# Index and adapter loads moved between queues at the start of a fused LoRA and FFN kernel

### Which function is being tuned?

```python
def lora_add(base, inp, A, B):
    Ab, Bb = A[layer_idx][lora_indices], B[layer_idx][lora_indices]
    t = einsum('bri,bni->bnr', Ab, inp)
    return base + einsum('bor,bnr->bno', Bb, t) * 0.5
gate = lora_add(x @ W_gate.T, x, A_gate, B_gate)      # x: 32 x 32 x 512, F = 1376
up   = lora_add(x @ W_up.T,   x, A_up,   B_up)
act  = silu(gate) * up
down = lora_add(act @ W_down.T, act, A_down, B_down)  # 512 columns
hits = softmax(down @ centroids.T / 0.1) > 0.01
dense = down @ weight.T + bias
out = x + where(any(hits, 1)[:, None] & any(hits, 0)[assignments][None, :], dense, 0)
```

### Which lines change?

- The two index loads leave SyncE's queue and become the first instructions of ScalarE, the replicated one first.
- SyncE issues block 0's adapter loads after the second up chunk instead of after the fourth.
- Block 1's adapter loads leave GpSimd: ScalarE issues one after each of its splits of weight chunks 2 to 5 (gate 2, gate 3, up 0, up 1). They now count on `ld_a[1]`.
- VectorE makes the row numbers before its splits of gate chunks 2 and 3, not after them.
- GpSimd's first gather waits for the row numbers and for up chunk 1 to have landed.

```diff
--- before.py
+++ after.py
@@ -163,7 +163,6 @@
     last_logits = sem("last_logits")
     y_half = sem("y_half")
     ones_ready = sem("ones_ready")
-    ld_a_first = sem("ld_a_first")
     down_half = sem("down_half")
     onehot_ready, max_done, shifted, exp_done, sum_done, hits_ready, query_ready = (sem(n) for n in (
         "onehot_ready", "max_done", "shifted", "exp_done", "sum_done", "hits_ready", "query_ready"))
@@ -272,13 +271,13 @@
         load_w0(sp, 0, 0)
         load_w0(sp, 0, 1)
         load_x(0, 1, 1)
-        sp.dma_start(idx_sb[0:1, :], idx.rearrange("(a n) -> a n", a=1)).then_inc(ld_idx, 16)
         for c in range(2, HC):
             load_w0(sp, 0, c)
-        sp.dma_start(idx_rep[:, :], idx_rows).then_inc(ld_idx_rep, 16)
-        for c in range(HC):
+        for c in range(2):
             load_w0(sp, 1, c)
         load_a(0, 0, 0)
+        for c in range(2, HC):
+            load_w0(sp, 1, c)
         for c in range(HC):
             load_w(1, c)
         sp.wait_ge(ld_w[1][HC - 2], 16)
@@ -343,10 +342,8 @@
         pool.wait_ge(consts, 4)
         pool.affine_select(out=own_batch[:, :, :, :], in_=own_batch[:, :, :, :], compare_op=ALU.is_ge, fill=0.0,
                            base=SEQ - 1, pattern=[[0, 2], [SEQ, BPB], [0, 2 * RANK]], channel_multiplier=-1).then_inc(consts, 1)
-        pool.wait_ge(ld_idx, 16)
-        for b in range(BPB):
-            load_adapter(pool, 1, 1, b, ld_a_first)
         pool.wait_ge(rows_ready, 2)
+        pool.wait_ge(ld_w[0][HC + 1], 16)
 
 
 
@@ -426,7 +423,11 @@
             split_x_hi(0, 0, first=True)
             split_w_hi(0, 0, 2)
             split_x_hi(0, 1, first=True)
-            split_w_hi(0, 2, 2 * HC)
+            act.wait_ge(ld_idx, 16)
+            for b in range(BPB):
+                split_w_hi(0, 2 + b, 3 + b)
+                load_adapter(act, 1, 1, b, ld_a[1])
+            split_w_hi(0, 2 + BPB, 2 * HC)
             split_b_hi(0, 0, first=True)
             split_w_hi(1, 0, 1)
             copy_tT(0)
@@ -520,6 +521,8 @@
             act.wait_ge(d_group, 3 * n + 3)
             at_group_hi(n + 1, 2)
 
+        act.dma_start(idx_rep[:, :], idx_rows).then_inc(ld_idx_rep, 16)
+        act.dma_start(idx_sb[0:1, :], idx.rearrange("(a n) -> a n", a=1)).then_inc(ld_idx, 16)
         act.wait_ge(consts, 5)
         act.activation(warm[:, :], ident[:, 0:1], ACT.Silu)
         pair(0, first=True)
@@ -631,9 +634,8 @@
             split_x_lo(0, 0)
             split_w_lo(0, 0, 2)
             split_x_lo(0, 1)
-            split_w_lo(0, 2, HC)
             adapter_rows()
-            split_w_lo(0, HC, 2 * HC)
+            split_w_lo(0, 2, 2 * HC)
             dve.wait_ge(consts, 5)
             split_b_lo(0, 0)
             adapters_in(0)
@@ -813,12 +815,7 @@
         def adapters_in(i):
             for v in range(2):
                 pe.wait_ge(ld_x[v], 16 * i + 16)
-                if v == 0:
-                    pe.wait_ge(ld_a[0], 16 * BPB * (i + 1))
-                elif isinstance(i, int) and i == 0:
-                    pe.wait_ge(ld_a_first, 16 * BPB)
-                else:
-                    pe.wait_ge(ld_a[1], 16 * BPB * i)
+                pe.wait_ge(ld_a[v], 16 * BPB * (i + 1))
                 for c in range(HC):
                     last = pe.matmul(bank[6][:, v * P:(v + 1) * P], x_raw[:, v, c, :], a_raw[:, v, :, c, :],
                                      start=(c == 0), stop=(c == HC - 1))
```

### Where does the old version spend its time?

How to read it: one execution, slowest core, us unless ns; L and a number is a source line. 1 busy time by engine, 2 the same in 40 slices (tenths; PEclk the granted TensorE clock), 3 DMA queues, 4 the chain that set the end, 5 groups by cost and what they waited for, 6 DMA issues and landing times.

```text
span 286.9 us, 4934 instructions
## 1 busy us (share of the span) xinstructions
PE 271.1 (94%) x1743; PEld 243.3 (85%) x1743; DVE 116.7 (41%) x224; ACT 106.1 (37%) x204; POOL 34.9 (12%) x43
## 2 busy tenths in 40 slices
PE   5984999999999999999999999999999999999990
PEld 5763779887889887798878899999999999999980
DVE  1806912412121503024126277453526254354666
ACT  4606804422123313044235297451423415150334
POOL 2502002000002100020000010322111120302000
PEclk9997899999999999999999999999999999999997
DMA  6879402224004126621301430523032120202007
GB/s 201 292 312 330 134 10 75 74 78 119 3 1 148 55 87 222 226 69 78 101 0 18 183 105 8 144 62 125 11 115 73 50 98 25 73 0 75 2 0 292
DMA packets 22064, 29.22 MB, mean 102 GB/s; under 512 B 2242, under 2 KB 14018, under 8 KB 22050
## 3 DMA queue, kind: packets, MB, share of 16 engines
q1 hardware_dynamic: 19810, 21.05, 22.9%
q0 software_dynamic: 2240, 8.00, 8.1%
HBM read 26.94 MB, written 2.10 MB: 101 GB/s over the span
## 4 chain that ended last, share of the span: by engine, by line
PE 88%; DMA 4%; ACT 2%; issue 1%; DVE 1%; POOLq 1%; SPq 1%; POOL 0%; ACTq 0%; DVEq 0%
PE bank L838 39%; PE bank L929 24%; PE bank L957 8%; PE bank L855 7%; PE bank L810 3%; DMA b_raw<-b_gu,pair_rows 3%; PE bank L823 2%; PE bank L944 1%; DMA idx_sb<-idx 1%; PE bank L951 1%; ACT bank L571 1%; PE bank L832 1%; POOLq L239 1%; PE bank L1034 0%; DVE b_split L236 0%
## 5 line engine op out<-in xcount | busy, mean ns | idle before, releaser
L838 PE MATMUL bank<-w_split,x_split 128*128 128x512 f32 (+1 forms) x576 | 129.4, 377 | 1.8 <-ACT w_split L233 1.7
L838 PEld LDWEIGHTS bank<-w_split,x_split 128*128 128x128 f32 x576 | 101.9, 189 | 20.5 <-issue 5.0
L929 PE MATMUL bank<-w_split,b_split 128*128 128x288 f32 (+1 forms) x336 | 49.4, 298 | 0.0
L929 PEld LDWEIGHTS bank<-w_split,b_split 128*128 128x128 f32 (+1 forms) x336 | 45.2, 189 | 0.0
L628 DVE TENSOR_TENSOR act_stage<-act_stage,bank 128x512 f32<-128x512 f32 (+1 forms) x24 | 14.1, 628 | 66.0 <-PE bank L855 54.4
L422 ACT ACTIVATE act_T<-bank 128x512 f32<-128x512 f32 (+5 forms) x32 | 13.9, 461 | 46.1 <-PE bank L810 46.1
L929 PE MATMUL bank<-w_split,at_first 128*128 128x288 f32 x192 | 26.9, 296 | 0.0
L416 ACT ACTIVATE act_stage<-bank 128x512 f32<-128x512 f32 (+1 forms) x24 | 12.0, 550 | 40.3 <-PE bank L855 40.3
L929 PEld LDWEIGHTS bank<-w_split,at_first 128*128 128x128 f32 x192 | 25.8, 188 | 0.2 <-issue 0.2
L360 POOL DMA_INDIRECT b_raw<-b_gu,pair_rows x12 | 11.6, 969 | 113.5 <-DVE b_split L236 104.1
L957 PE MATMUL bank<-w_split,b_split 128*128 128x288 f32 x168 | 24.2, 297 | 0.0
(11 more groups left out here) (85 smaller groups left out, 227.1 us busy)
## 6 DMA issues: line engine op xcount, KB each, us to landing
x_raw<-xT SPq DMA_DIRECT2D x8, 256.0 KB, 2.8
act_T<-wgu SPq DMA_DIRECT2D x8, 256.0 KB, 5.3
act_T<-wgu SPq DMA_DIRECT2D x4, 512.0 KB, 7.8
wd_raw<-wdT SPq DMA_DIRECT2D x2, 1024.0 KB, 8.3
act_T<-x_tok SPq DMA_DIRECT2D x8, 256.0 KB, 2.8
out<-act_T SPq DMA_DIRECT2D x8, 256.0 KB, 2.2
a_raw<-a_gu SPq DMA_DIRECT2D x28, 64.0 KB, 1.8
act_T<-wgu SPq DMA_DIRECT2D x4, 352.0 KB, 5.5
```

Of the source, the lines that this page charges most:

```text
L838: last = pe.matmul(acc(j, gu, u), x_part(u, xs, c), w_part(j, c, ws, gu), start=(c == 0 and (xs, ws) == (0, 0)), stop=False)
L929: last = pe.matmul(bank[2 * q + half][:, 0:HALF], at_part(as_, k, k + 1)[0:r, :], wd_split[0:r, k, ws, wd_cols(q, half)], start=(k == 0 an ...
```

### How long did it take before?

| | |
|---|---|
| time, median of 3 runs | 288.77 us (288.54 to 289.53) |
| the profiled execution | 288.59 us, its span 286.9 us |
| TensorE matmul busy | 271.1 us (94%) |
| VectorE, ScalarE, GpSimd busy | 116.7, 106.1, 34.9 us |
| DMA traffic | 29.22 MB, mean 102 GB/s |
| share of the closing chain | PE 88%, DMA 4%, ACT 2% |

### What was predicted before the run?

The first gather of B was taken to hold TensorE at the start: 3.1 us from earlier transposes plus about half of the clock's 2 us, 4.1 us, less 0.3 us for ScalarE's issues, net 3.8 us: 285.0 us, range 282.8 to 287.6.

### What happened to the run time?

Faster: a run takes 1.1% less time than it did.

The kernel after takes 285.89 us (median of 4 runs, 285.54 to 286.93), the kernel before 289.15 us beside it (288.54 to 290.54): 3.26 us less, a ratio of 0.9887 with a 95% interval of 0.9841 to 0.9932. The forecast was 285.0 us, within 282.8 to 287.6.

The account below looks back on a forecast made before the run.

Parts of the forecast that it names:

- The path: At the kernel's start, TensorE's 4.61 us idle ahead of the four transposes is set by the first gather of B.
- The gather's start: GpSimd's first gather of B starts at 10.7 us, set by up chunk 1, 1.3 us sooner.
- The gather's own time: First gather of B takes 7.5 us, lands at 18.2 us; transposes begin at about 22 us, 3.1 us won.
- The clock: TensorE's slow clock after the stop: idling of some 1.5 us instead of 4.6 returns about half of 2 us.
- ScalarE's four issues: Four added issues on ScalarE use up the slack among its splits; 0.3 us charged for TensorE's waiting.
- the forecast's rival: Up chunks 2 and 3 over a microsecond late, gather no sooner, TensorE idles in several places: 290 us; chance slower 0.06.

### Why was the prediction right, and where a term was off?

The kernel went from 289.15 to 285.89 us, 3.26 us, where 3.8 were forecast. The direction and the path hold. That the size came so near is in part luck, as three terms of the sum are off to opposite sides: the gather was to bring 3.1 us and brought 1.68, the clock was to give back about 1 us and gave back 1.77, and 0.3 us were charged that nothing cost.

- **The path.** Said: TensorE's 4.61 us stop at 20.5 us is set by the first gather of B (GpSimd's load of the adapter rows for the first step), and the transposes follow its landing by a fixed 3.75 us. That held: landing 21.34 and transposes 25.09 us before, 19.67 and 23.41 us after, 3.75 and 3.74 us apart.
- **The gather's start.** Said: 10.7 us, set by up chunk 1 (the second 256 KB load of the up weights), because GpSimd no longer issues four adapter loads first. Measured: 10.59 us. With the adapter loads moved to ScalarE and nothing else changed, the gather landed at 19.41 us and the kernel took 287.15 us (ratio 0.9939, 0.9915 to 0.9964), so this edit brings the landing forward: the four traces with these loads still ahead of the gather and nothing moved before it have it at 20.9 to 21.8 us. With the index loads back at their old places and the rest of the change kept, the gather started at 10.69 us and the kernel took 284.7 us (ratio 0.9899, 0.9822 to 0.9977): the early index is not needed. Without GpSimd's wait for up chunk 1 ahead of the gather it took 285.08 us, within the noise of the kernel after.
- **The gather's own time, the first step that missed.** Said: 7.5 us, as its queue is empty. Measured: 9.08 us, against 9.31 before. What lengthens it is hardly what stood ahead of it in its queue but what shares the DMA engines: with the 2 MB of weights for the second third of the columns held back until it had landed, it took 5.43 us; with them issued 1.5 us later than in the kernel after it took 6.6 us. The Trainium skill, "DMA: Bandwidth & Descriptors", section "Queues, rings and completion order", says that each DMA engine takes turns between the queues that have work for it; with 9.08 and 5.43 us from the same start (10.59 and 10.48 us), the traces agree. The transposes gained 1.68 us and not 3.1.
- **The clock, the second step that missed.** Said: about half of 2 us back, because the idling gets shorter. Measured: all of it, 1.77 us. The distance from the transposes to the second step's add of B fell from 17.45 to 15.68 us, and the granted clock from 25 to 30 us rose from 0.50 (the 1.2 GHz level) to 1.00 (2.4 GHz). The reason was wrong as well. The idling hardly got shorter, from 4.61 to 2.29 + 0.88 us; it was moved, since TensorE now waits for block 1's adapters ahead of the last up chunk. When that wait was moved behind this chunk, with the same loads and the gather's landing 0.4 us later, 1.79 us of idling stood ahead of the transposes, the clock fell to 0.50, the distance was 17.62 us and the kernel took 287.8 us (ratio 0.999, 0.9955 to 1.0025). In the kernel before, with the gap filled by 90 dummy matmuls, the clock stayed at 1.00 and the distance was 15.61 us at an unchanged start of the transposes (25.04 us). The Trainium skill, "TensorE: Matmul & The Clock Gate", section "What's actually happening", says that the gate sets the clock "based on how busy the PE has been recently"; both runs agree.
- **ScalarE's four issues, the third.** Charged: 0.3 us for late splits. ScalarE ended its last split of the first third at 14.98 us instead of 12.99, after a wait of 1.57 us for an up chunk to land. So the first half of the forecast's rival (up chunks late by over 1 us, TensorE idle in several places, 290 us) came true, and the second didn't: TensorE still had earlier work and ran 39 matmuls of the first chunks without a stop (9.18 us). What came too late for it were block 1's adapters: the four landed 2.3, 3.9, 5.3 and 7.9 us after their issue, for 2.29 us of waiting. With the second third's loads held back they took 2.4 to 4.3 us. The wait cost nothing: TensorE was still ready 0.88 us before the masked product was.

The main cause of the measured gain: the gather of B starts 1.44 us sooner, since the adapter loads ahead of it in GpSimd's queue are gone, which brings the transposes forward by 1.68 us; and the clock doesn't fall afterwards, 1.77 us, because the idling that is left is split around the last up chunk. The second half hangs on a load that happens to be late. Which of the remaining edits makes block 1's adapters late was not separated, but the traces point at how early SyncE issues the second third. In the kernel after it does so from 10.39 us, and TensorE waits 2.29 us for adapters; with the index loads back on SyncE it is 11.93 us, and the wait is 0.85 us; with the adapter move alone it is 11.77 us, and there is no wait. In this last kernel the idling stood in one piece of 1.92 us ahead of the transposes, the clock fell to 0.50 in the trace, and 287.15 us is what is left of the gain.

### What carries over to other kernels?

A small gather on the path is delayed first by what stands ahead of it in its own queue, and then by large transfers issued beside it that aren't needed yet (here 3.65 of 9.08 us); price both, the second by a run that holds them back. When a stall gets shorter, ask where the rest of it stands, since work placed between two waits can keep the clock up at the same total idling. An improvement that rests on such a placement should be tested by moving the wait alone.

### What did the runs show that was not expected?

The clock's answer to idling, by kernel (idling directly ahead of the transposes, and ahead of the last up chunk; granted clock from 25 to 30 us; distance over the same work, from the transposes to the second step's add of B):

| kernel | ahead of transposes | ahead of last up chunk | clock | distance |
|---|---|---|---|---|
| before | 4.61 | 0 | 0.50 | 17.45 |
| before, gap filled for 2.18 us | 3.38 | 0 | 0.61 | 17.76 |
| before, gap filled for 4.08 us | 1.47 | 0 | 0.73 | 16.50 |
| before, gap filled | 0 | 0 | 1.00 | 15.61 |
| adapter loads alone moved | 1.92 | 0 | 0.50 | 17.76 |
| adapter loads back on GpSimd | 1.85 | 0 | 0.66 | 16.45 |
| after, wait moved behind the chunk | 1.79 | 0 | 0.50 | 17.62 |
| after | 0.88 | 2.29 | 1.00 | 15.68 |
| after, gather not held for up chunk 1 | 0 | 2.58 | 1.00 | 15.67 |
| after, index loads back on SyncE | 0 | 0.85 | 1.00 | 16.64, with a stop of 0.80 |

Times are us, from one execution each. Each of these kernels waits 0.69 us more between the transposes and the first step's add of B. A wait of 2.58 us followed by 2.5 us of matmuls left the clock alone, while 1.47 us followed by the 0.63 us of the transposes and those 0.69 us did not. With the second third's loads held there was no idling ahead of the transposes and 1.93 us between them and the add, and the clock stayed at 1.00 from 25 to 30 us; a later stop of 4.37 us was followed by 0.50 from 36 to 38 us.

Between 1.4 and 2 us of idling ahead of the transposes, how far the clock falls does not follow the length in order (0.73, 0.50, 0.66, 0.50), and it is not the same in every execution. The mean clock of whole executions was 0.972 to 0.987 in 65 of the kernel before, 0.986 to 0.990 in four of the kernel after, 0.988 to 0.995 in ten with the gap filled, and 0.977 to 0.983 in eleven of twelve with the wait moved behind the chunk. With the adapter loads back on GpSimd it was 0.973 to 0.984 in seven of ten and 0.988 or more in the other three, which were the three fastest (285.92 to 286.56 us).

The other surprise is the adapters: 64 KB each, the last of them landed 7.9 us after its issue on ScalarE's queue while 512 KB loads ran on SyncE's, and 512 KB of gathered rows took 9.08 us beside them.
